# All four groups of a quad fetch their first tile's keys and values by window instead of three of them

## The chip, the cores and the metric

One core of a Trainium2 chip runs the whole kernel. The metric is the device time in microseconds (us); three runs of the kernel before took 4258.34, 4260.1 and 4262.18 us.

## The reference, cut to what matters

There are 6250 nodes with 128 features and 200,000 edges (src, dst), sorted by dst, with 64 attributes each. A graph convolution of five rounds comes first and isn't touched. What the change touches is the edge attention behind it:

```python
Q = (nodes @ wq + bq).reshape(n, H, DK)          # H = 8, DK = 16
K = (nodes @ wk + bk).reshape(n, H, DK)
V = (nodes @ wv + bv).reshape(n, H, DK)
row, col = (edge_index[0], edge_index[1])        # row = src, col = dst
Qr = Q[row]
scores = (Qr * K[col]).sum(-1) * inv_sqrt_dk
ef = (edge_attr @ we + be).reshape(-1, H, DK)
scores = scores + (Qr * ef).sum(-1) * inv_sqrt_dk
es = jnp.exp(scores)
denom = jax.ops.segment_sum(es, row, num_segments=n)
w = es / (denom[row] + 1e-08)
msg = w[..., None] * V[col]
out = jax.ops.segment_sum(msg, row, num_segments=n).reshape(n, -1)
return out @ wo + bo
```

## The kernel before

The kernel first sorts the edges into records in memory (`rec_d`): by block of 128 src nodes, and inside a block by dst. Each block is padded to whole pairs of tiles; a tile is 128 edges. A group is four tiles (two pairs), a quad is four groups, at positions q = 0 to 3. There are 101 quads. The projections store a table of keys and values (`kv_d`, one row of 256 floats, 1 KB, for each node).

The attention stage (`attend`) is a loop over quads on every engine, written out by hand. `steps` gives each engine its operations with a number of groups by which each lags: TensorE does, in the round of group g, `round_spots` of g - 1, `pick_values` of g - 2, `sums` of g - 4, `turn` of g and `query` of g - 1. The engines meet through counting semaphores, the `rec` and `kv` buffers are four deep (R) and most others two (S).

For a group, one-hot matrices of the src node in its block are made (VectorE, L1958), turned by TensorE (L1776) beside the attributes (L1778), evacuated by ScalarE (L1865, L1872), and multiplied with the block's queries (L1805) and the edge weights (L1809): that is `query`. VectorE adds keys, multiplies and reduces to scores (L1981 to L1984), ScalarE takes the exponential (L1899), VectorE forms the messages (L1989), TensorE sums them by node (L1823, `sums`) and VectorE adds them to the result (L2002, L2007).

Keys and values of the dst nodes reach a tile in one of two ways. GpSimd gathers the rows of one tile by an indirect DMA (L1744). Or, for the first tile of a group whose position is in `PICKS`, SyncE loads a window of 256 neighbouring rows of the table (L1706), VectorE marks for each edge its row in the window (`spot`, L1970), TensorE turns the marks (L1787), ScalarE evacuates them (L1871), and TensorE multiplies them with the window: the keys are added onto the attribute part of the query (L1815), the values go to a free part of a bank (L1798, `pick_values`). ScalarE then lifts keys (L1885) and values (L1894) to SBUF, scaled by `goodcol`, and copies the group's one-hot matrix in two parts (L1874, L1875) and not in one (L1877).

A group is good if its first tile's dst nodes span less than 256 rows. One that isn't gets a zero weight for its first tile in the loop, and the tile is redone by gather behind the loop (`again`, L2015 to L2042, L1908 to L1914, L1834 to L1840).

Of the kernel before, what the change touches and what calls it, by code (L numbers as in the profile page):

```python
# [52 lines left out]
GP = 2 * P  # L53
NG = -(-(E // GP + 1 + NB) // 8) * 4
NPR = 2 * NG
PICKS = (0, 1, 2)
ROWS = 2 * P
REC = 68
RD, RL = F, F + 1
# [48 lines left out]
class Kernel:  # L108
# [5 lines left out]
    def sem(self, name):  # L114
        if name not in self.sems:
            self.sems[name] = self.stack.enter_context(self.nc.semaphore(name))
        return self.sems[name]
# [5 lines left out]
def build(nc, io, out, upto=9):  # L123
    k = Kernel(nc, io)
    with k.stack:
# [39 lines left out]
        with ExitStack() as late:  # L165
# [3 lines left out]
            k.att, k.kq = k.sb("att", [P, 2, GT, F], FP32, late), k.sb("kq", [P, 2, GT, D], FP32, late)  # L169
            k.spot = k.sb("spot", [P, len(PICKS), ROWS], BF16, late)  # L170
            used = 4 * GT * (REC + 2 * D + P + MW) + 2 * GT * (F + D) + len(PICKS) * P
            k.sb("graph_rest", [P, GRAPH + LATE - used], FP32, late)
# [1394 lines left out]
def attend(k):  # L1567
# [10 lines left out]
    with ExitStack() as s:  # L1578
# [11 lines left out]
        def of(tile, n):  # L1590
            given[0] += n
            assert given[0] <= NP
            return tile[:, given[0] - n:given[0]]
        window = of(k.x1t, len(PICKS) * 2 * 2 * D).rearrange("p (x o c) -> p x o c", o=2, c=2 * D)
        basecol = of(k.x1t, NG).bitcast(I32)
# [6 lines left out]
        total, chosen = of(xin, 8)[0:1, :], of(xin, 8)[0:1, :].bitcast(I32)  # L1602
        left, hits = (of(xin, len(PICKS) * NQ)[0:1, :].rearrange("p (x q) -> p x q", q=NQ) for _ in range(2))
        onesrow = of(xin, P)[0:1, :]
# [7 lines left out]
        rl, kl = [sem(f"group_loaded{q}") for q in range(R)], [sem(f"kv_gathered{q}") for q in range(R)]  # L1612
        wl = [sem(f"rows_loaded{q}") for q in range(len(PICKS))]
        spotted, picked, lifted = sem("spots_turned"), sem("values_picked"), sem("keys_and_values_lifted")
        NPICK, NONE = len(PICKS), 65536.0
        nth = lambda q, i: i * NPICK + (PICKS.index(q) + 1)
# [556 lines left out]
```

How the kernel before makes its waits and increments, by code:

```python
    def link(self, ins):  # L97
        ins.then_inc(self.sem, 1)
        self.n += 1
        self.engine.wait_ge(self.sem, self.base + self.n)
        return ins
# [187 lines left out]
            @block.sync  # L289
            def _(sp):
                sp.wait_ge(zeroed, 1)
                sp.dma_start(src_n[:, 0:TF], io["src_cols"]).then_inc(got_s, 16)
                sp.dma_start(src_n[0:TE, TF:TF + 1], io["src"][full:E].rearrange("(p c) -> p c", c=1)).then_inc(got_s, 16)
                sp.dma_start(heads[0:WP, :], io["dst_cols"][0:1, :].broadcast_to([WP, TF])).then_inc(heads_loaded, 16)
                for to, of in ((src_r, "src"), (dst_n, "dst")):
                    sp.dma_start(to[:, 0:TURNED].rearrange("p (s i) -> p s i", i=P),
                                 io[of][0:TURNED * P].rearrange("(s p i) -> p s i", p=P, i=P)).then_inc(got_n, 16)
                    sp.dma_start(to[:, TURNED:TF], io[of + "_cols"][:, TURNED:TF]).then_inc(got_n, 16)
                    sp.dma_start(to[0:TE, TF:TF + 1], io[of][full:E].rearrange("(p c) -> p c", c=1)).then_inc(got_n, 16)
                sp.wait_ge(ge_ready, 1)
                sp.dma_start(order[0:WP, :], io["dst"].rearrange("(p c) -> p c", p=WP)).then_inc(got_n, 16)
                sp.dma_start(follow[0:WP - 1, :], io["dst"][ORDER:E].rearrange("(p c) -> p c", c=ORDER)[:, 0:WORDS]).then_inc(got_n, 16)
                sp.wait_ge(filled, 16)
# [114 lines left out]
                def place(b, q):  # L418
                    v.wait_ge(placed, b + 1)
                    v.wait_ge(ranked, b + 3)
```

## Time and profile before

| | us |
|---|---|
| median of three runs | 4260.1 |
| profiled execution | 4260.1 |
| span of its trace | 4258.3 |
| TensorE matmuls busy | 3694.8 |
| TensorE weight loads busy | 2572.8 |
| VectorE busy | 2650.1 |
| ScalarE busy | 1610.5 |
| GpSimd busy | 3021.9 |

Busy times run over stages with different limits; the convolution ends before the attention stage, which fills the last two fifths of the span. Engine names in the rows are PE (TensorE's matmuls), PEld (its weight loads), DVE (VectorE), ACT (ScalarE), POOL (GpSimd) and SP (SyncE); a name with q is an engine's sequencer or DMA queue.

### The profile page before, as it was taken

How to read it: one execution, taken by the hardware profiler on the slowest of the kernel's cores; microseconds unless marked ns; L12 is line 12 of the kernel's file. 1: busy time of each engine (PE TensorE's matmuls, PEld its weight loads, DVE VectorE, ACT ScalarE, POOL GpSimd, SP SyncE). 2: the span in 40 equal slices, each digit the busy share in tenths (PEclk: the TensorE clock that was granted, in tenths of full speed). 3: DMA queues.
4: the chain of work that ended last, by engine and by line, in shares of the span. 5: the costliest groups of instructions: out<-in, count | busy, mean ns of one | idle time of the engine just before them, and what ended most of it. 6: DMA issues, size and time to landing. Idle time of an engine off the chain costs nothing.

```text
span 4258.3 us, 87384 instructions
## 1 busy us (share of the span) xinstructions
PE 3694.8 (87%) x23947; PEld 2572.8 (60%) x23948; DVE 2650.1 (62%) x5756; ACT 1610.5 (38%) x4192; POOL 3021.9 (71%) x2979
## 2 busy tenths in 40 slices
PE   5557777539999999999997699999999999999994
PEld 3234444224454454544544488888888888888883
DVE  8999999431131131311312588888888888888887
ACT  0036666330010010100101366666666666666661
POOL 3158877777777777777777577777777777777771
PEclk8989999869999999999999799999999999999997
DMA  9524545559989999899998366666666666666661
GB/s 374 229 82 167 216 165 216 180 175 332 358 300 357 337 319 357 300 357 345 310 357 271 104 172 179 179 177 178 178 177 179 177 179 180 176 178 178 179 179 51
DMA packets 497664, 969.12 MB, mean 228 GB/s; under 512 B 280680, under 2 KB 298036, under 8 KB 495689
## 3 DMA queue, kind: packets, MB, share of 16 engines
q1 hardware_dynamic: 347736, 630.30, 44.9%
q0 software_dynamic: 118704, 243.11, 18.9%
q10 hardware_dynamic: 31168, 95.09, 6.7%
q8 instruction: 20, 0.33, 0.0%
q14 instruction: 36, 0.29, 0.0%
HBM read 767.81 MB, written 200.41 MB: 227 GB/s over the span
## 4 chain that ended last, share of the span: by engine, by line
POOL 44%; PE 27%; issue 17%; DVE 4%; DMA 2%; ACT 1%; DVEq 0%; POOLq 0%; SPq 0%; ACTq 0%
POOL records L1032 37%; PE ps L1805 6%; POOL kv L1744 6%; PE ps L1823 6%; PE ps L1809 5%; PE ps L1798 3%; PE ps L1815 2%; PE ps L1778 1%; PE ps L1776 1%; DMA kv<-kv_table,rec 1%; PE ps L1438 1%; PE ps L1787 1%; POOL recs L1014 0%; DVE kq L1982 0%; DVE kq L1981 0%
## 5 line engine op out<-in xcount | busy, mean ns | idle before, releaser
L1032 POOL DMA_INDIRECT records<-recs,pos x1562 | 1620.2, 1037 | 479.8 <-issue 470.7
L1744 POOL DMA_INDIRECT kv<-kv_table,rec x1314 | 1310.2, 997 | 481.1 <-issue 393.3
L1154 PE MATMUL ps<-adj,mh 128*128 128x500 f16 (+1 forms) x6370 | 1308.1, 366 | 6.6 <-DVE mh L1305 6.2
L1154 PEld LDWEIGHTS ps<-adj,mh 128*128 128x128 f16 x6370 | 619.2, 97 | 674.4 <-issue 6.3
L1326 DVE TENSOR_TENSOR adj<-adj,quarter 128x128 f16<-128x128 f16 (+25 forms) x305 | 45.8, 208 | 772.5 <-DMA adj<-adj_full 764.9
L1809 PE MATMUL ps<-we,at 128*128 128x256 f32 x1616 | 466.4, 381 | 0.0
L1192 ACT ACTIVATE sc<-sc 128x1 f32<-128x1 f32 x6 | 1.2, 203 | 1216.2 <-DVE sc L1274 973.4
L1823 PE MATMUL ps<-msg,ohf 128*128 128x136 f32 x3232 | 449.0, 282 | 6.3 <-DVE msg L1989 6.3
L1805 PE MATMUL ps<-qn,oht 128*128 x3232 | 445.8, 281 | 3.4 <-ACT at L1872 1.2
L866 ACT ACTIVATE blk<-ps 128x490 f16<-128x490 f32 x625 | 335.0, 587 | 226.9 <-PE ps L795 225.9
L1805 PEld LDWEIGHTS ps<-qn,oht 128*128 128x128 f32 x3232 | 392.7, 192 | 45.7 <-issue 45.0
L1823 PEld LDWEIGHTS ps<-msg,ohf 128*128 128x128 f32 x3232 | 404.9, 191 | 7.5 <-DVE h L2007 7.1
L1981 DVE TENSOR_TENSOR kq<-kv,ps 128x384 f32<-128x384 f32 (+1 forms) x404 | 236.9, 586 | 119.7 <-ACT kq L1885 106.0
L1984 DVE TENSOR_REDUCE scores<-kq 128x32 f32<-128x512 f32 x404 | 277.1, 686 | 22.9
L1982 DVE TENSOR_TENSOR kq<-kq,ps 128x512 f32<-128x512 f32 x404 | 277.4, 687 | 14.0
L1989 DVE TENSOR_TENSOR msg<-kv,msg 128x512 f32<-128x512 f32 x405 | 276.6, 683 | 0.3 <-ACT msg L1914 0.3
L1798 PE MATMUL ps<-x1t,spot_t 128*128 128x128 f32 x1212 | 206.9, 293 | 57.2 <-issue 53.2
L1809 PEld LDWEIGHTS ps<-we,at 128*128 128x128 f32 x1616 | 253.3, 192 | 5.2
L1865 ACT ACTIVATE oht<-ps 128x512 f32<-128x512 bf16 x404 | 237.1, 587 | 0.9 <-PE ps L1778 0.9
L1885 ACT ACTIVATE kq<-ps,x1t 128x128 f32<-128x128 f32 x303 | 111.2, 367 | 325.4 <-PE ps L1809 325.3
L795 PE MATMUL ps<-deg,h 128*128 128x350 f16 x930 | 169.3, 311 | 68.5 <-DVE deg L689 68.4
L795 PE MATMUL ps<-h 128*128 128x350 f16 x945 | 171.7, 316 | 62.6 <-DVE h L689 60.6
(326 smaller groups left out, 5164.6 us busy)
## 6 DMA issues: line engine op xcount, KB each, us to landing
adj<-adj_full SPq DMA_DIRECT2D x420, 875.0 KB
x1t<-kv_table SPq DMA_DIRECT2D x303, 256.0 KB
adj_full<-blk SPq DMA_DIRECT2D x12, 6125.0 KB
records<-deg ACTq DMA_DIRECT2D x1, 56576.0 KB, 170.2
rec<-records SPq DMA_DIRECT2D x404, 136.0 KB
records<-recs,pos POOLq DMA_INDIRECT x1562
recs<-in_edge_attr ACTq DMA_DIRECT2D x18, 1344.0 KB, 13.2
kv<-kv_table,rec POOLq DMA_INDIRECT x1314
```

The source lines that it names most:

```text
L795: last = nc.tensor.matmul(PS[:, q, least * HC:end * HC], ohl[:, slot, x * WT + c, :], ohc[slot][:, at:at + wide], start=(c == 0), stop=(c ...
L866: A.activation(to[:, :, y * WD:(y + 1) * WD], PS[:, slot, 0:WC].rearrange("p (d h) -> p h d", d=WD)[:, 0:NB, :], ACT.Copy, scale=0.25).the ...
L1032: G.indirect_dma_start(out=k.rec_d, out_offset=bass.IndirectOffsetOnAxis(ap=k.pos[:, at:at + 1], axis=0), in_=k.recs[:, q, j, :], in_offse ...
L1154: last = mm(bank, mh[:, part, hi, :], adj[:, c, x * width:(x + 1) * width], start=(hi == 0 and part == 0), stop=True, skip_group_check=True)
L1744: G.indirect_dma_start(out=kv[:, q, j, :], out_offset=None, in_=k.kv_d, in_offset=bass.IndirectOffsetOnAxis(ap=rec[:, q, j, RD:RD + 1].bit ...
L1798: last = mm(PS[:, 6 + q % S, VALUE], spot_t[:, q % S, h, :], window[:, x, h, D:2 * D], start=(h == 0), stop=(h == 1))
L1805: mm(PS[:, 2 + q % S, j * P:(j + 1) * P], oht[:, q % S, j, :], k.qn[:, bass.ds(b[j // 2], 1), :].rearrange("p a c -> p (a c)"), start=True ...
L1809: last = mm(PS[:, 4 + q % S, j * P:(j + 2) * P], at[:, q % S, j // 2, :], we[:, :, :].rearrange("p j d -> p (j d)"), start=True, stop=not ...
L1823: last = mm(PS[:, 6 + q % S, j // 2 * MW:(j // 2 + 1) * MW], ohf[:, q, j, :], msg[:, q, j, :], start=(j % 2 == 0), stop=(j % 2 == 1))
L1982: ch.link(V.tensor_tensor(kq[:, q % S, :, :], kq[:, q % S, :, :], PS[:, 2 + q % S, :].rearrange("p (j c) -> p j c", c=D), ALU.mult))
L1984: V.tensor_reduce(sc[:, q % S, :], kq[:, q % S, :, :].rearrange("p j (h d) -> p (j h) d", d=DK), AX.X, ALU.add).then_inc(S_["scored"], 1)
L1989: return V.tensor_tensor(split(msg[:, q, tiles, 0:D]), split(kv[:, q, tiles, D:2 * D]), msg[:, q, tiles, D:MW].rearrange("p j (h o) -> p j ...
```

## The change

Position 3 joins the positions whose first tile comes by window:

```diff
--- before.py
+++ after.py
@@ -53,7 +53,7 @@
 GP = 2 * P
 NG = -(-(E // GP + 1 + NB) // 8) * 4
 NPR = 2 * NG
-PICKS = (0, 1, 2)
+PICKS = (0, 1, 2, 3)
 ROWS = 2 * P
 REC = 68
 RD, RL = F, F + 1
```

Through this constant, group 3 of each quad gathers three tiles and not four; it gets a window load, its marks, two transposes, eight more matmuls (four for the keys, four for the values), an evacuation, two lifts, and its one-hot copy in two parts. The tiles `spot` and `window` get a fourth buffer, the semaphores that count picks count four in a quad, and the small arrays that list the groups to redo become a third longer.

## Rows read from the trace of the kernel before

**Rows 1.** The page: busy tenths in 40 slices; groups of instructions; DMA issues.
```profile
PE   5557777539999999999997699999999999999994
...
L1744 POOL DMA_INDIRECT kv<-kv_table,rec x1314 | 1310.2, 997 | 481.1 <-issue 393.3
...
x1t<-kv_table SPq DMA_DIRECT2D x303, 256.0 KB
```

**Rows 2.** Busy us of each engine, clock and DMA from 2700 to 4000.
```profile
core 0: us, PE busy (x) PEld busy (x) DVE busy (x) ACT busy (x) POOL busy (x), PEclk, DMA share, GB/s
2700.00:4000.00 1300.00, 1253.98 (x10186) 1135.33 (x10185) 1089.64 (x2356) 822.06 (x2432) 983.49 (x989) 1.00 0.64 178
```

**Rows 3.** Groups, 2700 to 4000: count | busy us, mean ns | idle before, releaser.
```profile
L1744 POOL DMA_INDIRECT kv<-kv_table,rec x989 | 984.9, 996 | 316.8 <-issue 297.6 <-DVE msg L1989 19.2
...
L1815 PEld LDWEIGHTS ps<-x1t,spot_t 128*128 128x128 f32 x913 | 137.8, 191 | 11.7
...
L1798 PEld LDWEIGHTS ps<-x1t,spot_t 128*128 128x128 f32 x912 | 119.2, 191 | 77.3 <-issue 73.6 <-DVE h L2007 3.3
...
L1871 ACT ACTIVATE spot_t<-ps 128x256 f32<-128x256 bf16 x228 | 87.5, 384 | 0.0
...
L1970 DVE TENSOR_SCALAR spot<-row_of,x1t,rec 128x256 bf16<-128x256 bf16 x228 | 80.0, 351 | 0.0
```

**Rows 4.** The waits, 2700 to 4000: total us, times, longest.
```profile
PE ps L1798 <- issue: 40.5, 78, 0.6
...
DVE kq L1981 <- DMA kv<-kv_table,rec: 9.2, 16, 1.4
```

**Rows 5.** The chain of waits over little more than one quad: start, us, what.
```profile
3407.05 0.11 PE ps L1787 x2
3407.16 0.50 PE ps L1798 x4
...
3409.05 1.15 PE ps L1805 x8
...
3411.52 0.54 issue
3412.06 0.71 PE ps L1798 x4
...
3414.14 0.89 PE ps L1805 x8
...
3415.90 0.11 PE ps L1787 x2
...
3418.77 0.45 PE ps L1815 x4
...
3419.65 0.11 PE ps L1787 x2
...
3424.14 0.11 PE ps L1787 x2
...
3428.61 0.54 issue
```

**Rows 6.** The timeline of GpSimd: start, us, what, idle before it.
```profile
3407.51 0.95 POOL L1744 DMA_INDIRECT kv<-kv_table,rec  x1 [0.30 <-issue]
3409.74 0.95 POOL L1744 DMA_INDIRECT kv<-kv_table,rec  x1 [1.28 <-issue]
```

**Rows 7.** The timeline behind the query that ends at 3407.05.
```profile
3407.21 0.37 ACT L1885 ACTIVATE kq<-ps,x1t 128x128 f32<-128x128 f32 x1 [0.91 <-PE ps L1809]
...
3408.52 0.39 ACT L1872 ACTIVATE at<-ps 128x256 f32<-128x256 f32 x1
...
3409.05 0.63 PEld L1805 LDWEIGHTS ps<-qn,oht 128*128 128x128 f32 x5 [0.24 <-issue]
```

**Rows 8.** The waits of SyncE's queue, 2700 to 4000.
```profile
SPq L1723 <- DVE scores L1984: 821.5, 304, 3.8
```

**Rows 9.** The timeline from the loop's last sum to the finish.
```profile
4179.71 0.29 DVE L2007 TENSOR_TENSOR h<-h,ps 128x136 f32 x1
...
4193.90 0.56 DVE L2107 TENSOR_SCALAR inv<-h 128x392 f32<-128x392 f32 x1 [0.20 <-DVE h L2042]
```

## The prediction

> **What bounds the kernel now.** I read the page first, for the stages: the last two fifths of the span are the attention stage, and TensorE's digit there is 9 in nearly every slice [rows 1]. The change touches nothing before it. GpSimd issues 1314 gathers there and SyncE 303 window loads: 13 and 3 per quad in 101 quads, and one gather more for a single group that is redone [rows 1]. So the stage is 101 turns of one loop body, and all prices below are per quad.
>
> Next, the busy times of a steady stretch. The window 2700 to 4000 holds 76 quads (989 gathers by 13), so a quad takes 1300/76 = 17.11 us. TensorE is busy 1254.0 of the 1300 us (96.5%), its weight loads 87%, VectorE 84%, ScalarE 63%, GpSimd 76%, at a granted clock of 1.00, the 2.4 GHz level [rows 2]. GpSimd's 76% must not be read as idle time: between two gathers it has 316.8/989 = 0.320 us that the view calls issue, so 13 gathers take 13 x (0.996 + 0.320) = 17.1 us, all of the quad [rows 3]. Two engines therefore look like the bound, and the question is which one waits for the other.
>
> The waits answer it. TensorE's largest wait, in front of L1798, is 0.54 us once in a quad (the turn of its loop), and VectorE waits for a gather's landing 9.2 us in all 76 quads [rows 4]. GpSimd, though, has gaps longer than the usual 0.30 us, such as 1.28 us [rows 6], which can only be waits for a free buffer; over the stretch they are 316.8 - 989 x 0.30 = 20 us. An undisturbed gather takes 0.95 us and its gap 0.30, so 13 of them need 13 x 1.25 = 16.3 us [rows 6]. The gathers fit, narrowly; TensorE sets the pace, and the chain of waits in this stretch is its matmuls and its loop turn and nothing else [rows 5].
>
> How a quad is made up is read from the ends of the four queries. The query of position 1 ends at 3407.05, of 2 at 3411.52, of 3 at 3415.90, of 0 at 3419.65, of 1 again at 3424.14, of 2 again at 3428.61 [rows 5]. The steps are 4.47 (1 to 2), 4.38 (2 to 3), 3.75 (3 to 0) and 4.49 (0 to 1), together 17.09. Position 3, which doesn't pick, makes both short ones.
>
> The steps of 4.47 aren't TensorE's work alone. When a picked query ends at 3407.05, ScalarE lifts its keys (L1885, from 3407.21), packs, evacuates the one-hot matrix, the spots (L1871) and the turned attributes (L1872, 3408.52 to 3408.91), and only then may the next query start, at 3409.05; TensorE's weight load has waited 0.24 us [rows 7]. The query after such a wait takes 1.15 us for its first eight matmuls instead of 0.89 [rows 5]. This loop costs 2.0 us plus 2.47 us of query. Where the lift is missing, behind position 3, the query follows with no such wait.
>
> **The change part by part.** Position 3 now picks as well; each quad changes alike.
>
> Removed: one gather of 13, 0.996 + 0.320 = 1.32 us of GpSimd [rows 3]. It lies beside TensorE's work. GpSimd then needs 12 x 1.25 = 15.0 us, and its waits grow. What the slack gives back is at most VectorE's wait for landings, 9.2/76 = 0.12 us [rows 4]; I count nothing, as TensorE shows no wait behind it.
>
> Added on TensorE, in order, priced by what each takes in the chain [rows 5]:
> the two transposes of the spots (L1787), 0.11 us; the four matmuls that add the picked keys (L1815), 0.45; both fall between the ends of queries 2 and 3. The four that pick the values (L1798), 0.50; they fall between queries 3 and 0. Sum: 0.11 + 0.45 + 0.50 = 1.06 us. The transposes now stand first behind the loop turn, where an L1798 costs 0.71 and not 0.50 because the pipe is empty; L1798 of position 2 stands behind them, so this 0.21 is paid once, as before.
>
> Added by the loop through ScalarE: query 3 is now picked, so the lift of its keys stands ahead of everything that query 0 waits for. TensorE alone would take 3.75 + 0.50 = 4.25 from query 3 to query 0; by the steps 1 to 2 and 0 to 1 I take 4.47, so 0.22 more. Its bounds are nothing (the evacuation is in time) and 0.37 + 0.38 = 0.75 (L1885 and L1871 both lie fully on the path, each at its own duration [rows 3, 7]). Between queries 2 and 3 ScalarE now has L1871 (0.38) as well, but there TensorE's own way to the next query is longer, from 3411.52 to 3414.14, 2.62 us and 0.11 more after the change, against some 2.0 for ScalarE, so it is hidden with 0.7 us to spare; if that cover were gone it would cost up to 0.38.
>
> Added elsewhere at no cost: on ScalarE also the lift of the values (taken as L1885's 0.37) and a split of the one-hot copy; it is busy 822.1/76 = 10.8 us of 17.1, and its lift of the keys has stood idle 0.91 us for the query's end [rows 7]. On VectorE L1970, 0.351 us, against a shorter L1981; it is busy 14.3 of 17.1 [rows 2, 3]. If either cover failed, the 0.35 would be on the path. On SyncE one window load a quad. It stands behind the wait at L1723 for the scores of the group four back, and its own wait, for the values picked four groups back, is over by then; L1723 is the only wait of that queue [rows 8]. Behind it stands the load of the next records, for which VectorE, ScalarE and GpSimd wait, but it is issued rounds ahead. It brings 256 KB [rows 1] for the gather's 128 rows of 1 KB; at 178 GB/s a quad moves 17.1 x 178 = 3040 KB, so this is 4% more, in a stretch where the DMA engines are 64% busy [rows 2].
>
> Redone groups: the edge list that the reference draws, grouped by the kernel's own rule, has one first tile that reaches over its 256 rows at positions 0 to 2, which agrees with the one gather over 13 x 101, and none at position 3. So none is added. A redone group would cost at most the stretch from the last sum to the finish, 4193.90 - 4180.00 = 13.9 us [rows 9].
>
> Sum: 1.06 + 0.22 = 1.28 us a quad, x 101 = 129 us. The profiled execution took 4260.1 us with a span of 4258.3, and is itself the median of the three runs. 4260 + 129 = 4389 us, 3.0% slower.
>
> **The rivals.** (a) GpSimd is the real bound, and TensorE's 96.5% is stretched by waiting: then a quad shortens by 1.32 us, 101 x 1.32 = 133, to 4127. For it: the 17.1 us of gathers equal the quad. Against: TensorE is idle (1300 - 1254)/76 = 0.61 us, of which 0.54 is its loop turn, so there is no room for 1.06 us. It decides only if TensorE could absorb more than that.
>
> (b) TensorE's matmul rows hide headroom. Weight loads are busy 1135.3/76 = 14.94 us a quad; a picked position adds about (137.8 + 119.2)/228 = 1.1 us, and 16.1 us would be the new bound, 1.0 us less than now: 4159. Against: the chain has no gap between matmuls, and the eight of a query come at 0.89/8 = 0.11 us each where nothing is waited for [rows 5]. The Trainium skill (Perfetto Trace Analysis, Identifying the Most-Contended Engine) says just this: matmul busy share is a poor measure of how close one is to the limit, and weight-load busy share is to be read instead. By that rule the 96.5% would not bind, and the sum would be 4159 instead of 4389; by the rows it does bind.
>
> (c) TensorE's work alone: ScalarE is in time; 101 x 1.06 = 107, 4367.
>
> (d) The loop costs more than I take: 1.06 + 0.75 = 1.81 us, 101 x 1.81 = 183, 4443. For it: ScalarE would now have the lift in all four rounds and can't catch up in the light one. Against: the loop turn gives it 0.7 us once a quad.
>
> (e) The move does nothing, as GpSimd's relief (0.12 to 1.32 us) happens to pay for the 1.28 us: 4260. It needs the upper end of that relief, which the waits exclude.
>
> **How the numbers follow.** Forecast as summed, with 4375 to 4405 of its own: 0.72. (c) 0.11, (d) 0.10, (a) 0.03, (b) 0.02, (e) 0.02. The range runs from some 10 us under (c), 4356, to 4428, most of the way to (d); it leaves out (a), (b), (e) and the end of (d). A change under 0.2% (9 us) can't be told from none here. Faster 0.05, same 0.02, slower 0.93.
>
> **What would show it.** Gathers x1213, window loads x404; a quad of 18.4 us; steps between query ends of 4.5, 4.5, 4.9 and 4.5, the growth 0.56 in 2 to 3 and 0.72 in 3 to 0; a wait of ScalarE's lift for TensorE in all four rounds; no idle time of TensorE beyond the loop turn and some 0.25 us in front of L1805; GpSimd busy 12 x 0.996/18.4 = 65%; everything ahead of the attention stage unchanged. I'd be wrong if step 3 to 0 stayed under 4.0 us, if VectorE's waits for gathers had been what paced the rounds, if the added evacuations pushed the message or the scores behind a query, or if the granted clock left 1.00 under the denser load.

## The result: 2.97% slower

The changed kernel took 4392.99 us in the median of four runs (4384.28 to 4402.94), the kernel before 4261.14 beside it (4258.34 to 4281.08); the ratio is 1.0297, with a 95% interval of 1.0264 to 1.0330. The forecast was 4389 us, the range 4356 to 4428. The times of both kernels, and of most kernels below, fall into two clusters some 18 us apart (here 4260 and 4280, 4385 and 4401), so a median over few runs moves with their share; the profiled executions are all of the lower one, 4260.1 and 4383.4 us for these two.

The page of the changed kernel, its lines for those of [rows 1]:

```profile
PE   5557877369999999999995899999999999999994
...
L1744 POOL DMA_INDIRECT kv<-kv_table,rec x1213 | 1168.3, 963 | 747.2 <-DVE msg L1989 423.0
...
x1t<-kv_table SPq DMA_DIRECT2D x404, 256.0 KB
```

1213 gathers are 12 x 101 and one for the redone group, whose number hasn't changed; the window loads are 4 x 101. The same stretch as in [rows 2], and its waits for those of [rows 4], of the changed kernel (the second fence: total us, times, longest):

```profile
2700.00:4000.00 1300.00, 1267.04 (x10209) 1131.78 (x10208) 1030.01 (x2270) 850.41 (x2551) 818.44 (x851) 1.00 0.62 173
```

```profile
POOL kv L1744 <- DVE msg L1989: 296.0, 272, 1.2
ACT kq L1885 <- PE ps L1809: 285.1, 284, 1.2
...
PEld ps L1805 <- issue: 52.2, 212, 0.3
...
PE ps L1787 <- issue: 30.1, 71, 0.5
```

The stretch holds 851/12 = 70.9 quads, 18.33 us each, for 17.11 before. TensorE is busy 97.5% for 96.5%, its clock stays at 1.00; GpSimd falls from 76% to 63%, and its largest wait is now for VectorE's messages, that is, for a free buffer (296 us for the 19 of [rows 3]). VectorE waits for no landing of a gather any more: that row of [rows 4] is gone. TensorE's weight load waits in front of L1805 three times a quad (212 times), 0.25 us each.

The chain of waits over one quad of the changed kernel, for [rows 5]:

```profile
3403.08 0.11 PE ps L1787 x2
3403.20 0.50 PE ps L1798 x4
...
3405.09 1.15 PE ps L1805 x8
...
3407.55 0.41 issue
3407.96 0.28 PE ps L1787 x2
3408.25 0.67 PE ps L1798 x4
...
3410.29 0.89 PE ps L1805 x8
...
3411.62 0.44 PE ps L1815 x4
...
3412.49 0.11 PE ps L1787 x2
...
3414.49 1.15 PE ps L1805 x8
...
3416.96 0.11 PE ps L1787 x2
...
3421.43 0.11 PE ps L1787 x2
```

The queries of positions 1, 2, 3, 0 and 1 end at 3403.08, 3407.55, 3412.49, 3416.96 and 3421.43. The steps are 4.47, 4.94, 4.47 and 4.47 (18.35), for 4.47, 4.38, 3.75 and 4.49 (17.09) in [rows 5]. All of the growth is in 2 to 3 (0.56) and 3 to 0 (0.72). Times 101, the 1.24 us between 18.35 and 17.11 are 125 us; the profiled executions differ by 123.

### The profile page after: what moved, and what is told of

Read it like the earlier page. It is cut to its first block, busy times and chain, and to the rows that moved or that the text cites. A ratio compares the mean times of both kernels' runs of the same rounds, so it can differ in the third digit from the quotient of the medians.

```text
span 4381.6 us, 91625 instructions
## 1 busy us (share of the span) xinstructions
PE 3832.3 (87%) x24957; PEld 2675.4 (61%) x24958; DVE 2673.1 (61%) x5858; ACT 1730.6 (39%) x4596; POOL 2880.5 (66%) x2878
## 3 DMA queue, kind: packets, MB, share of 16 engines
q0 software_dynamic: 113856, 229.87, 16.9%
## 4 chain that ended last, share of the span: by engine, by line
PE 42%; POOL 37%; issue 12%; DVE 2%; ACT 1%; DMA 1%; DVEq 0%; SPq 0%; POOLq 0%; ACTq 0%
POOL records L1032 36%; PE ps L1805 10%; PE ps L1823 9%; PE ps L1809 8%; PE ps L1798 5%; PE ps L1815 4%; PE ps L1778 2%; PE ps L1776 2%; PE ps L1787 1%; PE ps L1438 1%; POOL recs L1014 0%; POOL recs L1015 0%; ACT deg L1481 0%; DVE deg L2141 0%; DVE st_f L2127 0%
## 5 line engine op out<-in xcount | busy, mean ns | idle before, releaser
L1744 POOL DMA_INDIRECT kv<-kv_table,rec x1213 | 1168.3, 963 | 747.2 <-DVE msg L1989 423.0
L1809 PE MATMUL ps<-we,at 128*128 128x256 f32 x1616 | 483.0, 381 | 0.0
L1805 PE MATMUL ps<-qn,oht 128*128 x3232 | 457.1, 285 | 5.2 <-ACT at L1872 1.2
L1805 PEld LDWEIGHTS ps<-qn,oht 128*128 128x128 f32 x3232 | 392.3, 191 | 75.9 <-issue 75.9
L1981 DVE TENSOR_TENSOR kq<-kv,ps 128x384 f32<-128x384 f32 x404 | 224.0, 554 | 223.5 <-ACT kq L1885 217.3
L1885 ACT ACTIVATE kq<-ps,x1t 128x128 f32<-128x128 f32 x404 | 148.3, 367 | 407.0 <-PE ps L1809 407.0
L1798 PE MATMUL ps<-x1t,spot_t 128*128 128x128 f32 x1616 | 272.5, 291 | 0.0
L1815 PEld LDWEIGHTS ps<-x1t,spot_t 128*128 128x128 f32 x1616 | 244.1, 191 | 20.7
L1815 PE MATMUL ps<-x1t,spot_t 128*128 128x128 f32 x1616 | 245.5, 274 | 0.0
```

Source lines behind the costliest of these rows:

```text
L1744: G.indirect_dma_start(out=kv[:, q, j, :], out_offset=None, in_=k.kv_d, in_offset=bass.IndirectOffsetOnAxis(ap=rec[:, q, j, RD:RD + 1].bit ...
L1798: last = mm(PS[:, 6 + q % S, VALUE], spot_t[:, q % S, h, :], window[:, x, h, D:2 * D], start=(h == 0), stop=(h == 1))
L1805: mm(PS[:, 2 + q % S, j * P:(j + 1) * P], oht[:, q % S, j, :], k.qn[:, bass.ds(b[j // 2], 1), :].rearrange("p a c -> p (a c)"), start=True ...
L1809: last = mm(PS[:, 4 + q % S, j * P:(j + 2) * P], at[:, q % S, j // 2, :], we[:, :, :].rearrange("p j d -> p (j d)"), start=True, stop=not ...
L1815: mm(PS[:, 4 + q % S, 0:P], spot_t[:, q % S, h, :], window[:, x, h, 0:D], start=False, stop=(h == 1), skip_group_check=True)
```

## The experiments

Each was compared with runs of the kernel before on the same chip; a time is a median where nothing else is said, and the 95% interval stands behind the ratio.

**The removed gather alone.** To ask what GpSimd's relief is worth, the kernel before lost the gather of position 3's first tile; the rest stayed.

```diff
-        gathered = lambda q: GT - (q in PICKS)
+        gathered = lambda q: GT - 1
...
             g_.sem_inc(S_["messages"], AHEAD)
+            G.memset(kv[:, R - 1, 0, :], 0.0).then_inc(sem("kv_blank"), 1)
...
-                j = GT - gathered(q)
+                j = int(q in PICKS)
```

> The kernel before without the gather of position 3's first tile, whose keys and values are zeros written once ahead of the loop; this leaves 25% of position 3's keys and values out of the result. It is the removed part of the change alone: 12 gathers a quad, TensorE, ScalarE and VectorE as before. Theory (TensorE and ScalarE's loop set the pace): at most VectorE's wait for landings goes, 0.1 us a quad, 4250 to 4260. Rival (GpSimd sets the pace): 1.3 us a quad, 4127.

Measured: 4257.4 us, ratio 0.9991 (0.9973 to 1.0009). A quad's steps are 4.47, 4.36, 3.75 and 4.47, 17.05 us, in the chain of this kernel:

```profile
3403.33 0.11 PE ps L1788 x2
...
3407.80 0.53 issue
...
3412.16 0.11 PE ps L1788 x2
...
3415.91 0.11 PE ps L1788 x2
...
3420.38 0.11 PE ps L1788 x2
```

By the interval that can't be told from no change. The trace shows what little there is: 17.05 us a quad for 17.11, 0.06 us of the 1.32 taken from GpSimd. In the kernel before most quads take 17.07 us, and a few are longer (up to 18.3), behind a VectorE that waited 0.9 to 1.4 us for a landing; here VectorE waits for none. GpSimd didn't set the pace before the change, although 13 gathers and their gaps filled the quad.

**One gather more.** The same question from the other side: position 2 is gathered too.

```diff
-PICKS = (0, 1, 2)
+PICKS = (0, 1)
```

> The kernel before with position 2 gathered as well, so two positions pick; compared with the kernel before. GpSimd then has 14 gathers a quad, TensorE about 1.28 us less. Theory (TensorE's added work and the wait for ScalarE's evacuation set the pace, GpSimd is just under it): GpSimd becomes the bound, 14 x 1.25 = 17.5 us at an undisturbed gather's 0.95 + 0.30, up to 14 x 1.316 = 18.4 at the mean and gap before; against 17.1 that is 40 to 130 us slower, 4300 to 4390, and the gathers run without a wait for a free buffer. Rival (TensorE alone sets the pace at any number of gathers): a quad of 15.8 us, 4130.

Measured: 4370.4 us, ratio 1.0252 (1.0216 to 1.0288). Its stretch 2700 to 4000, GpSimd's group in it, and the wait of VectorE for [rows 4]:

```profile
2700.00:4000.00 1300.00, 1125.51 (x8924) 1009.77 (x8922) 1021.19 (x2156) 698.57 (x2010) 992.72 (x1007) 1.00 0.59 161
```

```profile
L1744 POOL DMA_INDIRECT kv<-kv_table,rec x1007 | 993.7, 987 | 307.6 <-issue 277.4 <-DVE msg L1989 30.2
```

```profile
DVE kq L1981 <- DMA kv<-kv_table,rec: 85.2, 79, 2.5
```

Here GpSimd is the bound. Its gaps are 307.6/1007 = 0.305 us, almost the bare 0.30, a gather with its gap takes 1.29 us, and 14 of them 18.1 us, which is the quad (1300 x 14/1007). Yet it is busy 76%, the same share as in [rows 2], where it isn't the bound. TensorE is down to 87%. So 13 gathers need 13 x 1.29 = 16.8 us, or 16.9 at the mean of 0.996 in [rows 3], and the kernel before stood 0.2 to 0.3 us a quad from the other bound.

**TensorE's work alone.** The value matmuls are issued twice over in the kernel before.

```diff
-                for h in range(2):
+                for h in (0, 1, 0, 1):
                     last = mm(PS[:, 6 + q % S, VALUE], spot_t[:, q % S, h, :], window[:, x, h, D:2 * D], start=(h == 0), stop=(h == 1))
```

> The kernel before with the four matmuls that pick the values (L1798) issued twice over for each picked position; the second pass writes the same values again. Nothing changes on ScalarE, VectorE or GpSimd. Theory (a step takes the longer of TensorE's own way and ScalarE's loop): each pass adds 0.45 us to TensorE, of which 0.28 was free in steps 0 to 1 and 1 to 2, so 0.17 + 0.17 + 0.45 = 0.8 us a quad, 80 us, 4340. Rival 1 (TensorE's work simply adds): 3 x 0.45 = 1.35 us, 4396. Rival 2 (TensorE has headroom that its matmul rows hide, or GpSimd sets the pace): nothing, 4260.

Measured: 4324.3 us, ratio 1.0147 (1.0112 to 1.0181). Its chain, from the end of query 3:

```profile
3401.59 0.11 PE ps L1787 x2
...
3405.34 0.11 PE ps L1787 x2
3405.45 0.98 PE ps L1798 x8
...
3407.80 0.89 PE ps L1805 x8
...
3410.01 0.11 PE ps L1787 x2
...
3414.65 0.37 issue
3415.02 1.15 PE ps L1798 x8
...
3419.31 0.11 PE ps L1787 x2
```

The steps 3.75, 4.67, 4.64 and 4.66 make 17.72 us. In 0 to 1 and 1 to 2 the second pass adds 0.48 us (0.98 for 0.50) and costs 0.18 and 0.17, as the theory of the longer of two ways says, and the first matmuls of the query take 0.89 and not 1.15: TensorE no longer waits for ScalarE. In 2 to 3 it adds 0.44 (1.15 for 0.71) and costs 0.28, because the loop turn takes 0.37 us and not 0.54; why it is shorter wasn't found. So the quad grows by 0.63 us, and the theory's 0.8 were 0.17 too many, all of it in the loop turn; plain addition (1.35) and headroom (0) both fall.

**ScalarE's loop, first attempt: the lift behind the evacuations**, with three and with four positions that pick.

```diff
-            steps(act, ENG.Activation, ((lift_keys, 2), (pack, 0), (evacuate, 1), (weigh, 2), (lift_values, 2)))
+            steps(act, ENG.Activation, ((pack, 0), (evacuate, 1), (lift_keys, 2), (copy_onehots, 1), (weigh, 2), (lift_values, 2)))
```

(`copy_onehots` is the last part of `evacuate`, L1873 to L1877, made an operation of its own.)

> The kernel before (three positions pick) with ScalarE's order changed: the one-hot matrix, the spots and the attributes of group g - 1 are evacuated ahead of the lift of the keys of g - 2, the copies of the one-hot matrix behind it. Theory: the 0.28 us by which ScalarE's loop exceeds TensorE's own way in the steps 0 to 1 and 1 to 2 goes, so TensorE needs 4.19 + 4.19 + 4.38 + 3.75 = 16.5 us; GpSimd needs 13 x 1.25 = 16.3 undisturbed, 13 x (0.996 + 0.30) = 16.85 at the mean gather, so a quad of 16.5 to 16.85, 25 to 60 us faster: 4200 to 4235. Rival 1 (GpSimd already is the bound, at 13 x 1.316 = 17.1): unchanged, 4260. Rival 2 (the later lift makes VectorE's scores late, and the query waits for those): unchanged or slower.

> The changed kernel (all four pick) with the same new order on ScalarE. Theory: three steps of 4.47 fall to 4.19 and the one with the loop turn stays at 4.94, a quad of 17.5 us for 18.34, 84 us less than the changed kernel, about 4305, still slower than the kernel before by 1%, since TensorE's added work of about 1.06 us stays. Rival (the loop through ScalarE costs nothing by itself, all 1.25 us are TensorE's work): unchanged, 4390. Rival 2 (scores come too late): a new wait of TensorE in front of L1787 or L1805, and less than half of the 84 us.

Measured: 4347.9 us with three, ratio 1.0193 (1.0167 to 1.0218), and 4502.2 with four, 1.0567 (1.0532 to 1.0601). Both are slower, so both main expectations failed; of the rivals only that of late scores had the direction (with three it allowed for "slower"), and none had the size. The timeline of the kernel with four shows what closed (L1896 is the lift of the values, L1887 of the keys, L1983 VectorE's first use of them, L2009 its second addition):

```profile
3400.68 0.37 ACT L1896 ACTIVATE kv<-ps,x1t 128x128 f32<-128x128 f32 x1 [0.53 <-DVE h L2009]
...
3402.25 0.39 ACT L1887 ACTIVATE kq<-ps,x1t 128x128 f32<-128x128 f32 x1
...
3402.67 0.56 DVE L1983 TENSOR_TENSOR kq<-kv,ps 128x384 f32<-128x384 f32 x1 [0.95 <-ACT kq L1887]
...
3405.02 0.29 DVE L2009 TENSOR_TENSOR h<-h,ps 128x136 f32 x1
...
3405.47 0.37 ACT L1896 ACTIVATE kv<-ps,x1t 128x128 f32<-128x128 f32 x1 [0.54 <-DVE h L2009]
```

ScalarE's lift of the values waits for VectorE's addition, VectorE's chain starts with the lift of the keys, and that one now stands behind four operations which themselves stand behind the lift of the values of the round before. One turn takes 3405.47 - 3400.68 = 4.79 us, where the steps of TensorE it replaced took 4.47. The wait that the new order took from TensorE came back as a longer loop over ScalarE and VectorE.

**ScalarE's loop, second attempt: only the copy of the attributes moves ahead.** It needs nothing of the query, and the lift keeps its early place.

```diff
-            steps(act, ENG.Activation, ((lift_keys, 2), (pack, 0), (evacuate, 1), (weigh, 2), (lift_values, 2)))
+            steps(act, ENG.Activation, ((pack, 0), (lift_keys, 2), (evacuate, 1), (weigh, 2), (lift_values, 2)))
```

> The changed kernel (four pick) with the same move on ScalarE. GpSimd has over 2 us of slack a quad here, so this shows the loop's share alone. Theory: three steps of 4.47 fall to 4.19, the one with the loop turn stays near 4.94: 17.4 to 17.5 us for 18.34, 84 us or a little more, 4295 to 4310; what is left over the kernel before, about 1%, is the work the change adds to TensorE. Rival (no loop, all of it TensorE's work): unchanged, 4390.

Measured with four: 4298.3 us, ratio to the kernel before 1.0092 (1.0070 to 1.0113), so 95 us under the changed kernel's median, and 88 between the profiled executions (4295.3 for 4383.4). Its chain:

```profile
3404.72 0.11 PE ps L1787 x2
...
3408.92 0.11 PE ps L1787 x2
...
3410.91 0.89 PE ps L1805 x8
...
3413.11 0.40 issue
...
3418.02 0.11 PE ps L1787 x2
```

The steps are 4.20, 4.19 and 4.91 here, 17.49 us with the fourth (three of 4.19 and one of 4.91), the first matmuls take 0.89 in every round, and the wait in front of L1805 is gone from the trace. The change through the moved copy is the loop's share alone, 18.35 - 17.49 = 0.86 us: 0.28 in each of three steps, 0.03 in the one with the loop turn. Of a step of 4.47 us, 4.19 are TensorE's own way.

> The kernel before with one operation of ScalarE moved: the copy of the attributes (L1859), which needs nothing of the query, stands ahead of the lift of the keys, in the idle time in which ScalarE waits for the query's end. The lift stays ahead of the evacuations, so VectorE's scores come as early as before. Theory (a step is the longer of TensorE's own way, 4.19, and the loop over ScalarE, 4.47): the loop shortens by 0.31 to 4.16, so steps 0 to 1 and 1 to 2 fall to 4.19, TensorE needs 16.5 us, GpSimd 16.3 to 16.85: a quad of 16.5 to 16.85, 25 to 60 us faster, 4200 to 4235. Rival 1 (the loop was no cause, TensorE's work is all): unchanged, 4260. Rival 2 (GpSimd is the bound as soon as anything shortens): unchanged, with VectorE's waits for landings grown from 9 us to over 20 us in the stretch. Rival 3 (the lift comes too late for VectorE): slower, as when it was put behind the evacuations.

Measured with three: 4245.9 us, ratio 0.9960 (0.9945 to 0.9976): the fastest that computes the whole result. GpSimd's group and VectorE's wait for landings in this kernel, same stretch:

```profile
L1744 POOL DMA_INDIRECT kv<-kv_table,rec x998 | 986.4, 988 | 315.2 <-issue 274.7 <-DVE msg L1989 40.5
```

```profile
DVE kq L1981 <- DMA kv<-kv_table,rec: 19.2, 33, 1.8
```

The quad is 1300 x 13/998 = 16.93 us, 0.08 above the expected span of 16.5 to 16.85, and the gain 18 us instead of 25 to 60. GpSimd's 13 x 1.29 = 16.8 us are all but the quad, and the waits for landings have doubled from 9.2, just short of the second rival's mark of over 20; but that rival took the time as unchanged, and it isn't. The quads are no longer alike: half of them take under 16.8 us (most of these 16.72 to 16.75), the longest 18.6. What each of the two bounds is worth shows in the next kernel.

**TensorE's own pace with three.** The kernel of the last run without position 3's first gather, both edits as shown above.

> Three positions pick, ScalarE's copy of the attributes ahead of the lift of the keys, and the gather of position 3's first tile left out (its keys and values are zeros written once, so the result lacks them). With 12 gathers GpSimd can't be the bound, so this is TensorE's own pace with three picks. Theory: steps of 4.19, 4.19, 4.38 and 3.75, 16.5 us a quad (17.49 with four picks and the same order), so TensorE's own price of the fourth pick is 1.0 us; about 45 us under the kernel with the copy moved and all 13 gathers, 4200. Rival (that kernel's 16.96 us a quad is VectorE's or the loop turn's doing, not the gathers'): 4245 again.

Measured: 4232.4 us, ratio 0.9926 (0.9898 to 0.9955). The quad takes 1300 x 12/934 = 16.70 us (GpSimd issues 934 gathers in the stretch), 0.23 less than with all gathers (the profiled executions differ by 21.8 us, as 101 x 0.23 says), so the gathers did hold the last kernel back, by half of what was expected. The other 0.2 us over the theory's 16.5 sit in steps 3 to 0 and 0 to 1 (3.88 and 4.32 for 3.75 and 4.19). The timeline from the end of query 3 shows what holds TensorE there (L1991 forms the message, L1824 is `sums`, L1799 picks the values):

```profile
3411.51 0.69 DVE L1991 TENSOR_TENSOR msg<-kv,msg 128x512 f32<-128x512 f32 x1
...
3412.34 0.99 PEld L1824 LDWEIGHTS ps<-msg,ohf 128*128 128x128 f32 x8
...
3415.39 0.69 DVE L1991 TENSOR_TENSOR msg<-kv,msg 128x512 f32<-128x512 f32 x1
...
3416.21 0.52 PEld L1799 LDWEIGHTS ps<-x1t,spot_t 128*128 128x128 f32 x4
```

`sums` and `pick_values` both wait for VectorE's message. It ends at 3412.20 and 3416.08, and TensorE's next weight load follows 0.14 and 0.13 us behind, in every quad of the stretch alike; no trace here has a shorter distance between the two. The two messages are 3.88 us apart, the step itself, and VectorE has no idle time between them. So with three picks, the copy ahead and 12 gathers, VectorE sets two of the four steps, and TensorE's own 16.5 us a quad was not reached. This is read from the trace; no run took work off VectorE.

**What the change adds on VectorE and SyncE.** The kernel before with position 3's marks and its window load, both unused.

```diff
+                else:
+                    last = V.tensor_scalar(spot[:, q, :], row_of[:, :], basecol[:, bass.ds(g, 1)], rec[:, q, 0, RD:RD + 1].bitcast(I32),
+                                           ALU.add, ALU.is_equal)
...
+                    else:
+                        sp.wait_ge(sem("idle_window"), 16 * i)
...
+                        sp.dma_start(window[:, q, :, :], k.kv_d[bass.ds(at_, ROWS), :].rearrange("(p o) c -> p o c", o=2)).then_inc(sem("idle_window"), 16)
```

> The kernel before plus what the change adds to VectorE and SyncE for position 3, and nothing else: the marks (L1970) are made and a window of 256 rows is loaded into a fourth buffer, and neither is used. Theory: both are covered, 4260 within 0.2%. Rival (VectorE, busy 14.3 of 17.1 us, is close enough to the path to pass it on): up to 0.35 us a quad, 35 us, 4295; and GpSimd's gathers may slow down beside 8% more traffic (256 KB on 3040 KB a quad).

Measured: 4281.1 us, ratio 1.0020 (1.0001 to 1.0039), at the edge of what can be told from no change. Of its ten executions six took 4280 to 4284 us and four 4262 to 4266; of thirteen of the kernel before three took 4278 to 4285 and ten 4260 to 4265. The profiled execution took 4262.4 us. In its trace VectorE is busy 1108.9 us for 1089.6, its wait for ScalarE's lifted keys falls from 74.2 to 53.7 us, by what the marks fill, and DMA traffic rises from 178 to 193 GB/s. The work is covered in that execution; whether it makes those of 4281 more frequent stays open, as no trace shows one of them.

## Why the prediction was right, and where it was off

**What bounds.** TensorE and the loop through ScalarE set the pace, GpSimd didn't: the gather taken away was worth 0.06 us a quad, and the one added cost 1 us, with the quad then all gathers (18.1 us). The price of 13 gathers, 16.3 us, was too low; it was taken from an undisturbed gather, and with GpSimd as the bound one costs 1.29 us, so 16.8. That term was not in the sum, but it made rival (a) look further off than it was: 0.2 to 0.3 us a quad and not 0.8. Two readings behind it were too wide. The chain of [rows 5] is TensorE's alone for the quad shown, but not for the whole stretch, in which VectorE waited 16 times for a landing. And that GpSimd's longer gaps are waits for a free buffer isn't shown: there are ten in 989 gathers, one in some eight quads, and the trace names no releaser for any of them; all other gathers follow each other at 0.30 us.

**TensorE's added 1.06 us.** L1815 takes 0.44 in the chain after and L1798 0.50. Behind the loop turn the split came out otherwise: 0.41 + 0.28 + 0.67 = 1.36 us for turn, transposes and value matmuls, where 0.54 + 0.11 + 0.71 was counted, the same 1.36. Step 2 to 3 grew by the 0.56 forecast. In step 3 to 0, though, TensorE's part was 0.44 and not 0.50, because `sums` is cheaper behind L1798 than behind the transposes (the kernel before, behind the ends of queries 1 and 3):

```profile
3407.66 0.93 PE ps L1823 x8
...
3416.01 0.98 PE ps L1823 x8
```

**The loop through ScalarE, 0.22.** Step 3 to 0 is 4.47, and the wait in front of L1805 comes three times a quad for less than two before. With the copy moved ahead this step falls to 4.19 with four picks, where TensorE alone was counted at 4.25. So the loop cost 0.28 and TensorE 1.00, and the two errors of 0.06 cancel, because 4.47 was read from the steps that already had both. That the sum held here is the merit of this reading and not of the split.

**Cover.** L1871 between queries 2 and 3 was hidden: that query starts with 0.89. SyncE's only wait is still the one at L1723. No group more was redone. VectorE's wait for landings fell from 9.2 us to nothing; the prediction counted nothing for it, and it gave back the 0.06 us a quad that the gather taken away shows.

**Rivals.** (a) and (e) fall with the gather taken away. (b) falls with the doubled matmuls, in part: 1.40 us of work cost 0.63, so there was room for 0.77, but it was the wait for ScalarE and the loop turn, which the trace shows, and not room hidden inside matmul rows. The Trainium skill (Perfetto Trace Analysis, Identifying the Most-Contended Engine) has MFU (the share of the peak matmul rate that is reached) and weight-load busy share read in place of matmul busy share. The 4159 us that the prediction worked out from weight loads did not come: 4393 were measured. This case's traces show that share at 87% before and after, with TensorE at the pace in both. In the kernel with four picks and the copy ahead the chain is matmuls and the loop turn alone; there the share was 1180.8/1300 = 91%, and matmuls 98%. (c), 4367, leaves the loop's share out; (d), 4443, takes 0.75 us for it, and it was 0.28.

**The size.** The changed kernel's 18.33 us a quad are 1.28 more than the 17.05 of the kernel without the gather, the forecast sum exactly; against the kernel before it is 1.22 to 1.26, as the gather gives its 0.06 back. The profiled executions differ by 123 us for 129. The median lies at 4393 because two of its four runs took 4400 and 4403.

## What to carry to other kernels

Write out the ends of one recurring instruction over a turn of the loop and compare positions that differ: the price of making one like the others can be read there, waits included. Here that gave the sum right to 0.06 us, though its split into two causes was off by as much. Before a share of work is moved between two engines that are both near the bound, look for what neither is busy with: here a copy that stood on the wrong side of a wait was worth 0.86 us a quad with four picks, and the move cost 1.24. With three picks the same copy was worth only 0.18, as VectorE and the gathers stood close behind. An order on one engine has to be judged by every loop that runs through it; the lift put last relieved one engine and lengthened the loop of two others.

## What the runs showed of the hardware

An indirect gather of 128 rows of 1 KB occupies GpSimd for 0.95 us at its shortest and in the median, and 0.96 to 1.02 in the mean of these kernels; what stretches single ones to 1.3 us isn't shown. A gap of 0.30 us follows each, so GpSimd is at its limit at 76% busy. TensorE's loop turn is no constant. In the mean of a stretch it takes 0.42 us in the changed kernel and 0.39 with the copy ahead, where the transposes come first; with three picks it takes 0.54 behind a query that had waited (the chain before), 0.49 behind one that hadn't (copy ahead, 12 gathers), and 0.37 with the value matmuls doubled. So a query that hadn't waited makes it 0.03 to 0.05 us shorter; what makes the rest isn't shown. TensorE's weight load followed the end of the VectorE message it waited for by 0.13 to 0.14 us.
